# A convolution with softmax-selected weight sets: weight sums moved to TensorE and the prologue reordered

## The edit

The sum of the three kernel columns (point 0 of the weights) is formed by f32 matmuls with an identity matrix in three PSUM banks, in place of two additions per kernel row on VectorE. Point 1 is that sum less twice the middle column, three operations in place of one. The input head of point 0 goes from ScalarE to VectorE; the edges of points 2 and 3 and their first heads go ahead of the weight heads or between them. Two of the first fills are issued by ScalarE's queue, the residual's load comes after the first fill, the next pair's load goes ahead of most of the weight heads, and GpSimd no longer waits for the first weight head. First points of tile 2 go ahead of the logits, the softmax goes behind a seed. The second group of warm-up matmuls is left out and the wide one is cut from 10 to 6.

```diff
-WARM_SMALL = (28, 30)
-WARM_WIDE = 10
+WARM_SMALL = 28
+WARM_WIDE = 6
+        w_pt1 = [pair[2][:, 0, :], pair[2][:, 1, :], pair[1][:, 1, :]]
# SyncE
             first_fill(0, 0)
+            load_res(0, 0)
             first_fill(1, 0)
             first_fill(0, 1)
-            load_res(0, 0)
             first_fill(1, 1)
# TensorE
             group_sums(0)
-            warm_small(WARM_SMALL[1])
+            def kernel_point1(r, columns):
+                for kx in columns:
+                    last = nc.tensor.matmul(w_pt1[r], eye_mat[:, :], w_raw[:, r, kx, :], start=kx == 0, stop=kx == 1)
+                return last
+            pe.wait_ge(w_loaded[0], 16)
+            kernel_point1(0, (0, 2, 1)).then_inc(w_point1, 1)
+            pe.wait_ge(w_loaded[1], 16)
+            kernel_point1(1, (0, 2, 1)).then_inc(w_point1, 1)
+            pe.wait_ge(w_loaded[2], 16)
+            kernel_point1(2, (0,))
             pe.wait_ge(bounds_set, 2)
             pe.wait_ge(w_chain, 2)
             nc.tensor.matmul(w_bank[:, 0:2], ones[:, :], tiny[:, :], start=True, stop=False)
             nc.tensor.matmul(w_bank[:, 0:2], ones[:, :], w_max[:, :], start=False, stop=True).then_inc(w_added, 1)
+            kernel_point1(2, (2, 1)).then_inc(w_point1, 1)
...
-            for i in range(2):
+            for i in range(3):
                 first_point(i, 0, 0, i == 0)
+            for i in range(3):
+                first_point(i, 1, 0, i == 0)
             pe.wait_ge(c_tails, 1)
-            pe.wait_ge(h_done, 1)
             pe.wait_ge(h_first, 2)
             pe.wait_ge(t_first, 2)
             logits(0)
-            for i in range(2):
-                first_point(i, 1, 0, i == 0)
-            first_points(2, 0)
# ScalarE
+            def fill_beside():
+                pts, cols = slice(0, 2), slice(0, PW + FIRST_PAIRS)
+                act.wait_ge(h_first, 2)
+                act.dma_start(op[0][0:C, 1, pts, cols], v_head[0:C, pts, cols]).then_inc(first_in[0], 16)
+                act.dma_start(op_two[0][C:P, :, cols],
+                              v_head[0:C, 1, cols].unsqueeze(1).to_broadcast([C, 2, PW + FIRST_PAIRS])).then_inc(first_in[0], 16)
             bound_of(0)
             first_heads(1, 0)
             bound_of(1)
             bound_of(2)
-            first_heads(0, 0)
+            fill_beside()
+            act.wait_ge(scale_ready, 1)
+            for k in range(2, NP):
+                edge(0, k)
+            first_heads(2, 0)
             act.wait_ge(w_chain, W_STEPS)
-            w_heads_of(0, slice(0, 1))
-            w_heads_of(0, slice(1, 2))
-            w_heads_of(0, slice(2, 3))
+            for r in range(K):
+                w_heads_of(0, slice(r, r + 1))
+            load_ahead(1)
+            first_heads(3, 0)
+            w_heads_of(1)
             first_heads(1, 1)
             first_heads(0, 1)
-            first_heads(2, 0)
-            w_heads_of(1)
-            first_heads(3, 0)
             w_heads_of(2)
             copy_m1(0, 0)
             w_heads_of(3)
...
-            exponentials(0, 0)
             copy_m1(1, 0)
             first_heads(2, 1)
+            exponentials(0, 0)
             first_heads(3, 1)
-            load_ahead(1)
# VectorE
-            def kernel_sum(r):
-                dve.wait_ge(w_loaded[r], 16)
-                dve.tensor_tensor(w_sum[:, r, :], w_raw[:, r, 0, :], w_raw[:, r, 2, :], ALU.add).then_inc(w_sums, 1)
-            def kernel_point1(r):
-                dve.wait_ge(w_sums, r + 1)
-                dve.tensor_tensor(w_pts[:, 0, r, :], w_sum[:, r, :], w_raw[:, r, 1, :], ALU.add).then_inc(w_point1, 1)
-            def kernel_point2():
-                dve.wait_ge(w_sums, K)
-                dve.wait_ge(w_bounds, K)
-                dve.tensor_tensor(w_pts[:, 1, :, :], w_sum[:, :, :], w_raw[:, :, 1, :], ALU.subtract).then_inc(w_point2, 1)
+            def kernel_point2(r):
+                dve.wait_ge(w_point1, r + 1)
+                if r == 2:
+                    dve.wait_ge(w_heads[0], K)
+                dve.scalar_tensor_tensor(w_pt2[:, r, :], w_raw[:, r, 1, :], -2.0, w_pt1[r], ALU.mult, ALU.add) \
+                    .then_inc(w_point2, 1)
+            def first_head():
+                dve.wait_ge(v_first[0], 1)
+                dve.wait_ge(h_first, 1)
+                dve.tensor_scalar(v_head[:, 0, PW:PW + FIRST_PAIRS], v_pts[:, 0, 0:FIRST_PAIRS], norm_scale[:, 0:1], None,
+                                  ALU.mult).then_inc(h_first, 1)
             first_input_point(0)
             input_tails_of(1, 0, 1)
-            kernel_sum(0)
-            kernel_point1(0)
+            first_head()
+            input_tails_of(0, 0, 2)
             first_input_point(1)
-            kernel_sum(1)
-            kernel_point1(1)
             weight_bound()
+            kernel_point2(0)
             scales()
-            input_tails_of(0, 0, 2)
-            kernel_sum(2)
-            kernel_point1(2)
+            kernel_point2(1)
+            first_point_tail(0)
+            first_point_tail(1)
+            kernel_point2(2)
+            first_point_tail(2)
+            input_tails_of(2, 0, 3)
+            input_tails_of(3, 0, 4)
+            second_point_tails()
             coupler_parts()
-            first_point_tails()
-            kernel_point2()
             input_tails_of(1, 1, 1)
             input_tails_of(0, 1, 2)
-            input_tails_of(2, 0, 3)
-            second_point_tails()
-            input_tails_of(3, 0, 4)
+            last_point_tails(2, 0)
+            last_point_tails(2, 1)
+            seed(0, 0)
             with_bias(0, 0)
             maximum(0, 0)
             less_maximum(0, 0)
-            last_point_tails(2, 0)
-            last_point_tails(2, 1)
-            seed(0, 0)
+            last_point_tails(3, 0)
             add_up(0, 0)
-            last_point_tails(3, 0)
             invert(0, 0)
             last_point_tails(3, 1)
# GpSimd
             inverse_deviation(0)
-            pool.wait_ge(w_heads[0], 1)
             for k in range(2, NP):
                 raw_point(k, LOADS - 1)
```

More of the change, by code:

```diff
@@ L92, in program @@
         w_raw = sb("w_raw", [P, K, K, N])
-        w_sum = sb("w_sum", [P, K, N])
-        w_pts = sb("w_pts", [P, 2, K, N])
+        w_junk = sb("w_junk", [P, K, N])
+        w_pt2 = sb("w_pt2", [P, K, N])
         w_head = sb("w_head", [P, NP, K, N], F16)
@@ L113, in program @@
         bias_all = sb("bias_all", [P, C])
-        mats = sb("mats", [P, 2, P])
-        mean_mat, diff_mat = (mats[:, k, :] for k in range(2))
+        mats = sb("mats", [P, 3, P])
+        mean_mat, diff_mat, eye_mat = (mats[:, k, :] for k in range(3))
         minus_half = sb("minus_half", [P, 1])
@@ L178, in program @@
         w_added = sem("w_added")
-        w_sums = sem("w_sums")
         w_point1 = sem("w_point1")
@@ L299, in first_fill @@
                 sp.dma_start(op[0][0:C, 0, pts, cols], heads[:, :, cols]).then_inc(landed, 16)
-                sp.dma_start(op[0][0:C, 1, pts, cols], heads[:, :, cols]).then_inc(fifth, 16)
+                if g or part:
+                    sp.dma_start(op[0][0:C, 1, pts, cols], heads[:, :, cols]).then_inc(fifth, 16)
                 sp.dma_start(op[0][C:P, 1, pts, below], heads[:, :, above]).then_inc(landed, 16)
-                if g == 0:
+                if g == 0 and part == 0:
+                    pass
+                elif g == 0:
                     sp.dma_start(op_two[0][C:P, :, cols], v_head[0:C, 1, cols].unsqueeze(1).to_broadcast([C, 2, width])) \
@@ L452, in _ @@
             pe.wait_ge(ready, 1)
-            warm_small(WARM_SMALL[0])
+            warm_small(WARM_SMALL)
             pe.wait_ge(mats_loaded, 16)
             group_sums(0)
-            warm_small(WARM_SMALL[1])
+            def kernel_point1(r, columns):
[8 more added lines that the diff above has]
+            kernel_point1(2, (0,))
             pe.wait_ge(bounds_set, 2)
@@ L522, in first_heads @@
                 act.wait_ge(v_first[k], ((1, 2), (2, 3), (2, 3), (2, 3))[k][part])
-                if k >= 2 and part == 0:
-                    edge(0, k)
+                if k >= 2:
                     act.wait_ge(edge_done, k - 1)
@@ L604, in w_heads_of @@
                 if k < 2:
[L605 to L608, removed]
+                    act.wait_ge((w_point1, w_point2)[k], rows.stop)
+                if k == 0 and rows.start < 2:
+                    act.wait_ge(w_point2, rows.stop)
+                src = (w_pt1[rows.start], w_pt2[:, :, :], w_raw[:, :, 0, :], w_raw[:, :, 2, :])[k]
+                dst = w_head[:, k, rows.start, :] if k == 0 else w_head[:, k, :, :]
+                act.activation(dst, src, ACT.Copy, scale=half_scale[:, 0:1] if k < 2 else scale[:, 0:1]).then_inc(w_heads[k], 1)
             def bound_of(r):
@@ L614, in bound_of @@
                     act.wait_ge(w_bounds, r)
-                act.activation(w_pts[0:C, 1, :, :], w_raw[0:C, r, :, :], ACT.Abs, accum_out=w_max_part[0:C, r:r + 1]) \
```

(22 more changed lines are left out.)

## The computation

```python
def _gn(v, G=32, eps=1e-05):
    g = v.reshape(B_, G, C_ // G, H_, W_)
    m = jnp.mean(g, axis=(2, 3, 4), keepdims=True)
    s = jnp.var(g, axis=(2, 3, 4), keepdims=True)
    return ((g - m) / jnp.sqrt(s + eps)).reshape(v.shape)

# on _gn(x):
logits = conv(x, coupler_w) + coupler_b          # 1x1, 64 -> 8
sel = softmax(logits, axis=1)
sel = sel / sel.sum(axis=1, keepdims=True)
conv = conv(x, w) + bias                         # 3x3, 64 -> 8 sets of 64
result = x + einsum('bschw,bshw->bchw', conv, sel)
```

## The kernel as it stood

| | before |
|---|---|
| median of 3 runs | 346.08 us (345.93 to 346.24) |
| the profiled execution's own time | 345.96 us |
| its span | 344.2 us |
| TensorE (PE) busy | 325.8 us, 95% |
| VectorE (DVE) busy | 282.4 us, 82% |
| ScalarE (ACT) busy | 108.9 us, 32% |
| GpSimd (POOL) busy | 229.9 us, 67% |
| granted TensorE clock, 10 to 20, 20 to 30, 30 to 40, 40 to 50 us | 1.00, 0.70, 0.96, 1.00 |
| first multiply by the selection weights | 41.05 us |

### Profiler output for the unedited kernel

The page is one execution under the profiler, slowest core; times in us unless marked ns, Lnnn a source line. Parts: engine busy times, 40 slices in busy tenths (PEclk is TensorE's granted clock), DMA queues, the critical chain, the costliest instruction groups (busy, mean ns, idle before and its releaser), DMA issues.

```text
span 344.2 us, 5508 instructions
## 1 busy us (share of the span) xinstructions
PE 325.8 (95%) x1730; PEld 157.3 (46%) x1730; DVE 282.4 (82%) x508; ACT 108.9 (32%) x159; POOL 229.9 (67%) x329
## 2 busy tenths in 40 slices
PE   8959599999999899999999999999999899999993
PEld 8924244444544344444544344444544344444441
DVE  2789999997799697877799688887799687777786
ACT  1758262155411152164411152164411111111110
POOL 3420288899995489899874489899863499433343
PEclk9987999999999999999999999999999999999998
DMA  6543989507980298008980297009830496001002
GB/s 215 218 89 82 268 211 213 126 0 195 215 222 2 73 239 182 1 0 212 186 235 1 81 231 179 0 0 234 178 80 0 112 237 146 0 24 46 1 1 69
DMA packets 30230, 41.34 MB, mean 120 GB/s; under 512 B 2112, under 2 KB 23232, under 8 KB 29824
## 3 DMA queue, kind: packets, MB, share of 16 engines
q1 hardware_dynamic: 29328, 37.49, 45.9%
q10 hardware_dynamic: 880, 3.58, 3.4%
HBM read 11.97 MB, written 4.72 MB: 48 GB/s over the span
## 4 chain that ended last, share of the span: by engine, by line
PE 72%; DVE 23%; issue 4%; DVEq 1%; POOL 0%; POOLq 0%
PE pair L390 41%; PE pair L402 14%; PE pair L398 10%; PE w_bank L450 5%; DVE high L792 4%; DVE pair L791 3%; DVE half L800 3%; DVE pair L777 2%; DVE pair L775 2%; PE side L380 1%; DVE v_tail L977 1%; DVE w_tail L948 1%; DVE w_tail L917 1%; DVE w_tail L924 1%; DVE mix L759 0%
## 5 line engine op out<-in xcount | busy, mean ns | idle before, releaser
L390 PE MATMUL pair<-w_head,op 128*128 128x512 f16 x864 | 234.7, 381 | 9.0 <-DVE half L800 4.9
L390 PEld LDWEIGHTS pair<-w_head,op 128*128 128x128 f16 x864 | 83.4, 98 | 113.0 <-DVE half L800 9.5
L402 PE MATMUL pair<-w_tail,op 128*128 128x512 f16 x288 | 109.7, 381 | 0.5 <-DVE w_tail L951 0.5
L577 ACT ACTIVATE m_sb<-pair 128x512 f32<-128x512 f32 x72 | 42.9, 596 | 202.4 <-PE pair L402 194.0
L1106 POOL TENSOR_TENSOR quarter<-half 128x256 f32<-128x256 f32 x71 | 52.7, 742 | 64.6 <-DVE half L800 63.9
L791 DVE TENSOR_TENSOR pair<-pair,sel_now 128x512 f32<-128x512 f32 x71 | 49.4, 696 | 39.0 <-PE pair L402 38.9
L800 DVE TENSOR_TENSOR half<-pair,high 128x512 f32<-128x512 f32 x71 | 49.1, 692 | 9.5
L398 PE MATMUL pair<-w_tail,op_two 128*128 128x512 f16 x144 | 54.6, 379 | 0.1
L775 DVE TENSOR_TENSOR pair<-pair,m_sb 128x512 f32<-128x512 f32 x72 | 49.6, 689 | 0.0
L777 DVE TENSOR_TENSOR pair<-m_sb,pair 128x512 f32<-128x512 f32 x72 | 49.3, 684 | 0.0
L792 DVE TENSOR_TENSOR high<-pair,sel_now 128x512 f32<-128x512 f32 x71 | 48.3, 680 | 0.0
(11 more groups left out here) (107 smaller groups left out, 192.3 us busy)
## 6 DMA issues: line engine op xcount, KB each, us to landing
op<-v_head SPq DMA_DIRECT2D x14, 600.0 KB, 8.2
x_res<-x_pix SPq DMA_DIRECT2D x8, 576.0 KB, 6.5
op_two<-v_head SPq DMA_DIRECT2D x14, 300.0 KB, 9.2
op<-v_tail SPq DMA_DIRECT2D x14, 300.0 KB, 6.2
op<-v_head SPq DMA_DIRECT2D x14, 288.0 KB, 8.5
out<-y_out SPq DMA_DIRECT2D x7, 576.0 KB, 3.9
x_raw<-x ACTq DMA_DIRECT2D x3, 1152.0 KB, 9.7
w_raw<-weight SPq DMA_DIRECT2D x3, 768.0 KB, 8.5
```

Of the source, the lines that this page charges most:

```text
L390: nc.tensor.matmul(dst, op[b][:, 0, j, at + r * PW:at + r * PW + P], w_head[:, j, r, :], start=fresh and r == 0, stop=False, skip_group_ch ...
L402: return nc.tensor.matmul(dst, op[b][:, 1, j, at:at + P], w_tail[:, j, 0, :], start=False, stop=True, skip_group_check=True)
L577: act.activation(m1_sb[:, i % LOOK, :], pair[i % SETS_OF_BANKS][:, 0, :], ACT.Copy).then_inc(m1_copied, 1)
```

## Expected

VectorE was taken to set the time over the first 41 us, then TensorE-bound rounds repeat. About 6.3 us removed from VectorE less 2.8 us put in gave 3.5 us net: 342.6 us, range 341.2 to 344.9.

## Timing with the edit

Faster: a run takes 1.0% less time than it did.

The kernel after takes 342.61 us (median, 342.56 to 342.63) against 346.16 us before in the same session: a ratio of 0.9897, 95% interval 0.988 to 0.9914. That is 3.55 us less. The profiled span falls from 344.2 to 340.8 us.

What follows compares the result with a forecast made beforehand.

Steps and rivals of the forecast that it cites:

- VectorE sets the time of the first multiply: First 41 us: VectorE almost without idle time from 12.4 us to the multiply at 41.05; each microsecond earlier shortens the end.
- 6.3 us removed from VectorE: VectorE before the first multiply: three w_sum adds, three first-weight-point adds and the second point's subtraction go, about 6.3 us.
- 2.8 us put in: VectorE before the first multiply: three 512-column second-point operations and one input head, about 0.7 us each, 2.8 us.
- 3.5 us net: VectorE before the first multiply: 6.3 us removed against 2.8 us put in, 3.5 us net off the end.
- The three new operations: VectorE, second weight point: three operations of 512 columns, about 0.7 us each.
- the filled wait of 0.76 us: VectorE ahead of the magnitude: 0.76 us of idle time is now filled with useful work.
- GpSimd's last two points moving earlier: GpSimd operations beside the 1.18 us add move into an earlier stretch; a gain set against new waits, no separate size.
- new waits for weight heads: VectorE waits for the weight heads, which come in three pieces; set against the two gains, no separate size.
- The price on TensorE: Seven f32 sums ahead of the bound's matmuls, estimated 0.9 us each, from 11.0 to 17.3 us; bound at about 17.9.
- The other side: TensorE sums at half clock, 1.8 us each, seven end at 23.6, time about 347.8 us; slower by over 0.2%: chance 0.08.
- the softmax is only moved: Softmax work: only moved by the change, with no gain or cost booked.
- the loads that move earlier have slack: DMA loads: those that move earlier find idle queues and have slack; no cost booked.

## Afterwards

### Why the prediction was right

The main cause: VectorE sets the moment of the first multiply by the selection weights, and moving the weight sums to TensorE, with one input head and its tail moved into the wait that this opens, brings that moment 3.6 us earlier (37.42 us in place of 41.05). With these two parts alone, every other line in the old order, the kernel took 342.59 us; the whole change took 342.61, the kernel before 346.16.

- That VectorE sets the time of the first multiply, and that the end follows it, was right, and shown. In fourteen kernels, from 341.1 to 347.1 us, the span less the moment of the first multiply lay between 303.2 and 303.8 us.
- The sum was 6.3 us removed from VectorE and 2.8 us put in, 3.5 us net. The net was right: the multiply moved by 3.63 us, the time by 3.55. The three new operations took 0.67 to 0.69 us each as estimated, the head 0.51 in place of 0.7 us.
- That the net came out so closely is in part luck. The sum counts all work taken off VectorE as gained. But four of the six additions, 2.75 us, stood ahead of the weights' bound, for which VectorE waits on ScalarE and TensorE as well, and the operation behind the bound came only 0.45 us earlier (17.98 us in place of 18.43). That is some 2.3 us short. About as much came in from what the sum had as a cost or didn't have: the head and one of the three new operations lie ahead of the bound, inside that 0.45 us (0.51 and 0.67 us); the head's tail moved there too (0.7 us); and an operation on the coupler's weights, which stood beside GpSimd, fell from 0.77 to 0.24 us. Together that is 2.4 us. This account is worked out from the rows of the two traces and fits to 0.2 us; no run measures its terms one by one.
- The removed work alone was worth 1.9 us. With the sums on TensorE and all else in the old order the kernel took 344.24 us: VectorE then waited 1.56 us for ScalarE's bound and 0.87 us for TensorE, in the place where four of the additions had been. The head, which the prediction booked as a cost, is what lets the tail behind it go into this wait. With it the time fell from 344.24 to 342.59 us. By the rows some 0.7 us of this is the tail; about 1.1 us are two small coupler operations that no longer stood beside GpSimd, which was not expected.
- The prediction set two gains, the filled wait of 0.76 us and GpSimd's last two points moving earlier, against new waits for weight heads. Those were 0.17 us. What stood against the gains was another thing: in their new place, where they no longer wait for the first weight head, GpSimd's points lengthen two VectorE operations from 0.82 to 1.09 and 1.35 us. With that wait put back the kernel took 342.39 us, 0.2 us less, so this part of the change costs time.
- The price on TensorE, about 0.9 us for a 512-column f32 product, so that seven end at 17.3 us, had the right size: seven took 6.28 us and ended at 17.3 us. They had little slack: with two more of them ahead of the bound the time rose by 1.2 us to 343.83. The other side, sums at half the clock, did not occur; the clock was granted in full from 10 to 30 us. A better row for the estimate stood in the kernel before: thirty f32 products of 128 columns in 6.94 us, 0.23 us each and not 0.32; four times that is 0.92 us. Four f16 products of 512 columns in a row (0.65/3 = 0.22 us apart) come to 0.87 us, about the 0.90 us of one f32 product. That agrees with the Trainium skill, "FP8 and Floating Point Precision", TensorE Precision Notes, which counts four passes for true f32.
- That the softmax is only moved was right, and it holds for the rest of the order too: fills, edges, heads of points 2 and 3, loads and softmax together add nothing beyond the two parts (342.61 against 342.59 us). With the sums back on VectorE, at one choice of their places, and the new order kept, the kernel took 347.01 us, more than before, since VectorE had next to no idle time left to fill.
- That the loads that move earlier have slack was right for the time and wrong for the wait: the early load of the next x delayed a fill, and TensorE started its first products of points 2 and 3 at 33.2 us and not at 31.05. With that load put back the time was 342.55 us, the same.
- The clock of TensorE from 20 to 30 us rose from 0.70 to 1.00 of full speed with the change. More warm-up in the kernel before raised it just so and left the time at 346.42 us, so the clock is not the cause.

Rows of the kernel before that the third point uses, VectorE and GpSimd:

```profile
21.60 0.77 DVE L959 TENSOR_SCALAR cw_pts<-cw_pair,half_scale 128x32 f16<-128x32 f32 x1
```

```profile
19.97 2.37 POOL L1083 TENSOR_TENSOR v_pts<-x_raw 128x368 f32<-128x368 f32 x2 [7.59 <-ACT w_head L607]
```

### What to carry to other kernels

Work taken off the engine that sets the end is worth its length only as far as no wait takes its place: look at what the engine would wait for next, and move something that it has to do anyway into that gap. Here the removal was worth 1.9 us, and moving a head and a tail into the gap 1.7, of which by the rows only 0.7 us is the filled gap and the rest two small operations that came out from beside GpSimd. Find one event that the end follows at a fixed distance, here the first multiply, and judge every part by it: a TensorE gap of 3.4 us, half the clock and a delayed fill moved it by nothing. When a sum comes out, check its terms too: here a shortfall of 2.3 us and gains of the same size lay under a net that was right. GpSimd's work was cheaper beside VectorE operations that read PSUM (342.39 us) than beside operations with two inputs in SBUF (343.16 us).

### What the runs showed of the hardware

GpSimd and VectorE held each other up only where VectorE read SBUF alone, and not everywhere there. Beside GpSimd's two points, VectorE's three tails with both inputs in SBUF took 3.19 us in place of 2.19, two additions 1.30 and 1.17 in place of 0.69, and a 16-column operation 0.87 in place of 0.23. Tails with one input in PSUM took 1.53 us for two with or without GpSimd beside them, and GpSimd's points themselves 1.58 us there, against 2.09 in the kernel after and 2.37 in the kernel before. VectorE's statistics of x, which read one input and that in SBUF, didn't slow GpSimd either: in the kernel before they ran from 6.36 to 9.47 us, and the seven GpSimd points from 6.41 us on took 5.46 us, 0.78 each, the last four of them, mostly behind the statistics, 3.14 us or 0.79 each. The Trainium skill, "SBUF — State Buffer", Who interferes with whom, says that a VectorE instruction with two SBUF inputs contends with a GpSimd instruction that reads SBUF, and that one with at most one SBUF input does not, outside VectorE's two-port modes; the tails, the additions and the statistics agree. The 16-column operation has one SBUF input besides its scale; whether it ran in such a mode no row shows. Its time, near that of one of GpSimd's two operations (0.8 us), fits the statement there that in these modes the engine that issues first holds the shared ports for its whole instruction and the other blocks; which of the two issued first is not shown, as their rows start at 19.11 and 19.12 us.

In the kernel after, TensorE's products behind the gap of 3.4 us ran at the lower of its two levels, 1.2 GHz (granted clock 0.50 from 33.2 to 36.5 us, 1.46 us for three products), and at 2.4 GHz again behind them (1.00 from 36.6 to 40 us, 0.81 us for three). The stretch from 20 to 30 us, whose gaps were 0.64 us at most, was granted the full clock; in the kernel before, with gaps of 1.97 and 1.38 us there, the same stretch was granted 0.70.
